# Causal attention: scores issued ahead of attend, and VectorE's shift ahead of its normalise

## The edit

In TensorE's loop over the batches of a pass scores of batch n+2 stands ahead of attend of batch n. In VectorE's loop shift of batch n+2 stands ahead of normalise of batch n. The waits, the buffers and the instructions stay as they are.

```diff
@@ tensor, one_pass
                 if n % 2 == 0 and not end:
                     project(n // 2, i + 1)
-                attend(n, i)
                 if not (end and n + 2 >= NU):
                     scores(n + 2, i)
+                attend(n, i)
                 if not (end and n + 1 >= NU):
                     turn(n + 1, i)
             to_rows(i)
@@ vector, one_pass
                 if n % 2 == 0 and not end:
                     rotate(n // 2, i + 1)
-                normalise(n, i)
                 if not (end and n + 2 >= NU):
                     shift(n + 2, i)
+                normalise(n, i)
             add_rows(i)
```

## What the kernel has to compute

```python
q = (h @ wq.T).reshape(Bx, Tx, NH, HD).transpose(0, 2, 1, 3)
k = (h @ wk.T).reshape(Bx, Tx, NKV, HD).transpose(0, 2, 1, 3)
v = (h @ wv.T).reshape(Bx, Tx, NKV, HD).transpose(0, 2, 1, 3)
q = q * cos + _rotate_half(q) * sin
k = k * cos + _rotate_half(k) * sin
k = jnp.repeat(k, NREP, axis=1)
v = jnp.repeat(v, NREP, axis=1)
scores = jnp.einsum('bhtd,bhsd->bhts', q, k) / jnp.sqrt(jnp.float32(HD))
scores = jnp.where(causal[None, None], scores, jnp.float32(-1e+30))
att = jax.nn.softmax(scores, axis=-1)
y = jnp.einsum('bhts,bhsd->bhtd', att, v).transpose(0, 2, 1, 3).reshape(Bx, Tx, Cx)
x = x + y @ wo.T
```

## Baseline

| what | us |
|---|---|
| time, median of 3 runs | 2190.35 (2189.56 to 2193.79) |
| time of the profiled execution | 2188.44 |
| its span | 2186.7 |
| busy over the span: TensorE, VectorE, ScalarE, GpSimd | 1731.0, 1220.6, 850.9, 331.2 |
| busy in 80 us of the causal stage (1560 to 1640): TensorE, VectorE, ScalarE, GpSimd | 68.63, 67.08, 35.85, 33.39 |
| granted TensorE clock there | 1.00 |
| rotate of VectorE (L2312, two instructions) | 0.83 |
| adding the rows (L2345) | 0.49 |
| the multiply of normalise (L2336), alone and beside GpSimd's instructions | 0.24 and 0.64 to 0.71 |
| project, without a pause (L2115 to L2124) | 1.25 |
| turn (L2150 and L2151) | 0.60 |

### Profiler output for the unedited kernel

One profiled execution on the slowest core, in us unless ns is written; L12 is line 12 of the kernel. 1 busy time (PEld: TensorE's weight loads), 2 busy tenths in 40 slices (PEclk: granted clock), 3 DMA queues, 4 the chain that ended last, 5 costly groups with the idle time before them and its releaser, 6 DMA issues.

```text
span 2186.7 us, 38936 instructions
## 1 busy us (share of the span) xinstructions
PE 1731.0 (79%) x11340; PEld 1196.9 (55%) x11340; DVE 1220.6 (56%) x2501; ACT 850.9 (39%) x1894; POOL 331.2 (15%) x228
## 2 busy tenths in 40 slices
PE   6996766654437689999999997968888556999998
PEld 5985655542224357777777774557777452333332
DVE  4334454544356536666666664668888424655554
ACT  2233233332320435555555553434444213333333
POOL 0003000000000000000000000024444005655552
PEclk9999667566778559999999998979999557999999
DMA  6643000000001532212212224710000017445551
GB/s 116 104 65 106 1 0 0 0 3 3 0 0 35 110 81 56 54 49 54 54 48 55 54 52 147 248 31 19 19 19 14 17 27 141 106 106 106 118 110 27
DMA packets 189969, 128.88 MB, mean 59 GB/s; under 512 B 90432, under 2 KB 175800, under 8 KB 188408
## 3 DMA queue, kind: packets, MB, share of 16 engines
q1 hardware_dynamic: 189912, 128.17, 25.6%
HBM read 94.29 MB, written 33.56 MB: 58 GB/s over the span
## 4 chain that ended last, share of the span: by engine, by line
PE 65%; DVE 15%; ACT 10%; issue 6%; DMA 2%; SPq 1%; ACTq 0%; POOL 0%; DVEq 0%; POOLq 0%
PE banks L2711 9%; PE banks L480 5%; PE banks L2724 5%; PE banks L1617 4%; PE banks L1633 3%; PE banks L1605 3%; PE banks L2137 3%; PE banks L1832 3%; PE banks L1629 3%; PE banks L1591 2%; ACT jo_q L1676 2%; ACT jo_pr L1685 2%; PE banks L688 2%; PE banks L2448 1%; PE banks L2150 1%
## 5 line engine op out<-in xcount | busy, mean ns | idle before, releaser
L2779 ACT ACTIVATE ex_silu<-banks 128x464 f32<-128x464 f32 (+2 forms) x220 | 122.5, 557 | 225.7 <-PE banks L2712 225.7
L2843 POOL TENSOR_TENSOR ex_gz<-ex_z,ex_gate_rows 64x928 f32<-64x928 f32 x80 | 178.5, 2260 | 174.8 <-DMA ex_gate_rows<-gates_d 171.1
L1727 DVE TENSOR_REDUCE jo_max<-banks 116x4 f32<-116x580 f32 x160 | 121.9, 762 | 146.6 <-PE banks L1605 146.6
L2375 POOL TENSOR_TENSOR ca_k<-ca_t 128x290 f32<-128x290 f32 x32 | 25.6, 799 | 1145.8 <-DVE ca_t L2312 1145.8
L2711 PE MATMUL banks<-ex_z,ex_wup 64*128 64x464 f32 x320 | 168.0, 606 | 10.7 <-issue 10.7
L2712 PE MATMUL banks<-ex_gz,ex_wup 64*128 64x464 f32 x320 | 168.0, 606 | 0.0
L1633 PEld LDWEIGHTS banks<-jo_v,jo_pt 128*116 128x116 f32 x1280 | 156.8, 183 | 13.2 <-issue 0.3
L2820 DVE TENSOR_TENSOR ex_hid<-banks,ex_silu 128x464 f32<-128x464 f32 x160 | 101.5, 640 | 102.6 <-ACT ex_silu L2779 102.2
L1633 PE MATMUL banks<-jo_v,jo_pt 128*116 128x65 f32 x1280 | 150.7, 261 | 0.0
L1731 DVE TENSOR_TENSOR jo_sc<-banks,jo_max 116x580 f32<-116x580 f32 x160 | 121.8, 761 | 10.9
L1605 PE MATMUL banks<-jo_x,jo_q 64*116 64x145 f32 x1280 | 123.4, 312 | 1.2 <-ACT jo_q L1676 0.9
(11 more groups left out here) (440 smaller groups left out, 3596.7 us busy)
## 6 DMA issues: line engine op xcount, KB each, us to landing
po_cx<-ctx_d SPq DMA_DIRECT2D x64, 290.0 KB, 3.8
ex_gate_rows<-gates_d SPq DMA_DIRECT2D x20, 928.0 KB, 7.0
ctx_d<-jo_ctx SPq DMA_DIRECT2D x64, 280.0 KB
img<-in_x SPq DMA_DIRECT2D x96, 128.0 KB, 4.1
ex_gate_tail<-gates_d SPq DMA_DIRECT2D x160, 76.1 KB
jo_x<-xt_d SPq DMA_DIRECT2D x128, 36.2 KB, 2.1
ca_z<-zt_d SPq DMA_DIRECT2D x64, 72.5 KB, 2.2
ex_z<-zt_d SPq DMA_DIRECT2D x40, 116.0 KB, 2.7
```

Source lines behind the costliest of these rows:

```text
L2843: pool.tensor_tensor(gz[s][low, 2 * k:2 * k + 2].rearrange("c e (j p) -> c e j p", j=JG), z[s][low].rearrange("c (j p) -> c j p", j=JG).un ...
```

## Timing with the edit

Slower: a run takes 2.4% more time than it did.

The changed kernel takes 2243.56 us (median of 5 runs, 2241.8 to 2250.09) against 2190.35 us; the ratio is 1.0243 with a 95% interval of 1.0227 to 1.0259. The spans of the profiled executions are 2241.7 and 2186.7 us.

A forecast was written before the change was run, and what follows sets the result against it. VectorE's chain was taken to bound a causal pass: its work and waits sum to 16.5 us against 15.7, so 0.8 us a pass, 13 us over 16 passes, giving 2203 us; range 2187 to 2214 us.

The forecast's parts named there:

- attend's wait for ScalarE's copy: Before attend, twice a pass: scores, put into the gap, covers the copy of 1.14 us each, 2.3 us a pass.
- to_rows would wait for the last normalise: End of a pass: normalise now ends 2.75 us after shift began, and to_rows can start only at 2.9.
- the case that VectorE keeps up: Only 1.9 us before to_rows paid for 2.3 won, 0.4 us a pass, 2184 us; chance of faster 0.15.
- The chain of VectorE's work and waits: VectorE's pass from the last batch's shift: work and waits sum to 16.5 us against 15.7, 0.8 us lost.
- Its three waits: VectorE after the last normalise: 1.3 us for to_rows, 0.75 for project, 0.6 for scores.
- a shift: VectorE's step, 1.5 us undisturbed; three in a row after the wait for scores take 4.5 us.
- the multiply of normalise beside GpSimd's instructions: VectorE's three later normalises take 3.7 us, two of them about 0.4 us longer beside GpSimd.
- the size of VectorE's waits for TensorE in that chain: VectorE waits 1.3 us for to_rows, 0.75 for project, 0.6 for scores, then runs three shifts without a pause.

## Looking back

### Why the prediction was wrong

The main cause of the measured 53 us: the new order makes TensorE stand 2.4 to 2.8 us before to_rows (the output projection at the end of a pass) in every pass of the causal stage but the last, its granted clock falls to half there or just behind in 11 of the first 15 passes, and it then runs the next matmuls, for which VectorE waits, at 1.2 GHz. With five unused matmuls put into that wait, and nothing else changed, the clock stayed at 1.00 in all passes but the first, and the kernel took 2194.55 in place of 2243.56 us.

- **That attend's wait for ScalarE's copy would be covered** was right. It cost 11.4 us in 80 us before, and is gone after.
- **That to_rows would wait for the last normalise** was right. The prediction put 1.9 us on it for the case that VectorE keeps up; the trace shows 2.44 to 2.77 us. That this wait starts the loss is shown: with the order of before for the last of the four batches of a pass alone, the wait was gone, a pass took 15.01 us, and the kernel 2176.78 us, 0.5% faster than before.
- **The chain of VectorE's work and waits, 16.5 us a pass against 15.7 before,** was right for a pass at full clock, which took 16.27 us. Its three waits were 1.51, 0.72 and 0.48 us where the prediction had 1.3, 0.75 and 0.6. The rest is close in part by luck: a shift took 1.4 and not 1.5 us, while the multiply of normalise beside GpSimd's instructions lost 1.0 and 0.3 us and not 0.4 twice. By the passes, this part costs some 0.6 us each, 9 us over the stage; the whole kernel with the added matmuls took 5 us more than the kernel before (2194.55 against 2189.51 us in the same series).
- **The step that failed is the size of VectorE's waits for TensorE in that chain**: all of them were priced at full clock, and those behind the later scores at nothing. The prediction itself named an idle stretch of TensorE of 1.9 us or more, where the steady part before had none over 1.2 us, and didn't ask what it does to the clock. In a pass with the fall, to_rows took 2.17 us in place of 1.20, and project and scores behind it 2.2 and 2.6 us in place of 1.25 and 1.4. VectorE's three waits were then 2.48, 1.72 and 1.69 us, and two more came, 0.79 and 0.45 us, before later shifts: 7.1 us against 2.7 us at full clock. Nine of 14 passes took 20.6 to 21.0 us. By the starts of to_rows, 43.9 of 51.9 us over 14 passes came from the passes with the lower clock.
- **The range, up to 2214 us,** held the time of the new order nearly without the lower clock (2194.55 us with the added matmuls) and left no room for a clock that changes.

Each half of the change alone loses also, and only in part by the clock. With VectorE's half alone the kernel took 2296.02 us, and the one pass that ran at full clock took 18.77 us. With TensorE's half alone it took 2240.42 us, and passes at full clock took 16.96 us; there the wait is moved to turn, 1.68 us, behind which the clock fell as well.

### What to carry to other kernels

When a reordering moves a wait of TensorE, add up how long the engine stands in one piece, not only how long it stands in all: two waits of 1.14 us a pass left the clock alone here, while with one of 2.4 us or more a pass took 3.7 us longer on average, 3.1 us of it in passes with the lower clock, and this price was in the matmuls behind the wait. Where a change turns several short waits into a long one, price the matmuls that follow at half clock as a second case with a chance of its own. And look at the last step of a loop by itself: swapped for three of the four batches, the order gained 0.5%; swapped for the fourth too, whose result the end of the pass needs, it lost 2.4%.

### What the runs showed of the hardware

- In the changed kernel the clock fell in or behind idle stretches of 2.44 or 2.45 us (each time, 4 of 4 between 1497 and 1729 us) and, but not always, of 2.68 to 2.77 us (four passes went on at full clock behind one of 2.75 or 2.76). With TensorE's half alone it fell behind some waits of 1.68 and 1.76 us and not behind others of the same length. With the added matmuls it fell once, in the first pass, about 2 us behind a wait of 1.35 us, and never in the 14 passes after it, with waits of 0.8 to 1.1 us. It never fell in the steady part of the kernel before, with waits of 1.1 to 1.2 us, nor with the last batch put back, with one of 1.37 us a pass. So the length of the last idle stretch alone doesn't decide; no run here shows what else does.
- Each pass of the changed kernel that ran through at full clock was followed by one at the lower clock.
- VectorE's multiply in normalise, 0.24 us alone, took up to 1.27 us beside GpSimd's multiply in the changed kernel; before it had been 0.64 to 0.71 us. Two lines of the changed kernel's timeline:

```profile
1607.22 2.59 POOL L2380 TENSOR_TENSOR ca_qz<-ca_q,ca_tab_q 128x580 f32<-128x580 f32 x2
...
1608.67 1.24 DVE L2336 TENSOR_TENSOR ca_rows<-ca_rows,ca_rs 128x80 f32<-128x80 f32 x1
```

  GpSimd's two instructions end at 1609.81 and VectorE's at 1609.91 us. The Trainium skill ("SBUF — State Buffer", section "SBUF: two separate sides") says that the two engines take a shared pair of ports by an exclusive lock, held for a whole instruction, where VectorE reads two operands from SBUF and GpSimd reads SBUF too. By that rule the trace agrees: the multiply ends just behind the instruction of GpSimd that was running.
